# A layer norm moved from a stage of its own into the last recurrent sweep of a graph network

**Profile.** One profiled execution on the slowest core, in us unless ns is written; L12 is line 12 of the kernel. 1 busy time (PEld: TensorE's weight loads), 2 busy tenths in 40 slices (PEclk: granted clock), 3 DMA queues, 4 the chain that ended last, 5 costly groups with the idle time before them and its releaser, 6 DMA issues. The chain is left out here.

```text
span 18105.1 us, 293742 instructions
## 1 busy us (share of the span) xinstructions
PE 13363.7 (74%) x105838; PEld 9699.6 (54%) x105838; DVE 7286.3 (40%) x14618; ACT 6261.3 (35%) x17806; POOL 13289.3 (73%) x14083
## 2 busy tenths in 40 slices
PE   4777788888888888888888888888888333333333
PEld 4666566565565565655566565556566333333333
DVE  2111255554555455545555455545555222211111
ACT  0111245454454454444455445444455100000000
POOL 5777777776777677767777677767777677777777
PEclk9999999998999899989999899989999555555555
DMA  2333222222222222222222222222222111111111
GB/s 73 83 83 82 75 70 71 68 71 64 71 70 70 65 70 70 70 66 69 70 70 71 64 70 70 69 65 69 70 71 70 33 30 30 30 24 17 16 17 16
DMA packets 926392, 1085.22 MB, mean 60 GB/s; under 512 B 457883, under 2 KB 773734, under 8 KB 924966
## 3 DMA queue, kind: packets, MB, share of 16 engines
q1 hardware_dynamic: 452214, 731.96, 12.9%
q0 software_dynamic: 450144, 231.37, 9.6%
q10 hardware_dynamic: 22608, 102.90, 1.4%
HBM read 919.56 MB, written 145.58 MB: 59 GB/s over the span
## 5 line engine op out<-in xcount | busy, mean ns | idle before, releaser
L1075 POOL DMA_INDIRECT xg<-feat,src_idx x12504 | 11811.5, 945 | 4167.5 <-issue 3870.7
L1265 PE MATMUL bank<-xm,ehg 128*128 128x384 f32 x18756 | 7063.1, 537 | 1498.0 <-DVE xm L1106 1496.9
L1106 DVE SCALAR_TENSOR_TENSOR xm<-bank,rank_t,xg 128x384 f32<-128x384 f32 x9378 | 5425.6, 614 | 3134.6 <-DMA xg<-feat,src_idx 1911.3
L1265 PEld LDWEIGHTS bank<-xm,ehg 128*128 128x128 f32 x18756 | 3856.5, 210 | 4232.9 <-issue 1245.6
L1438 ACT ACTIVATE gb<-bank 128x384 f32<-128x384 f32 x9378 | 4602.3, 492 | 3373.7 <-PE bank L1265 3316.4
L1324 PE MATMUL bank<-xg,gb 128*128 128x32 f32 x6252 | 1390.0, 401 | 2529.0 <-DVE xg L1133 1282.7
L1324 PEld LDWEIGHTS bank<-xg,gb 128*128 128x128 f32 x6252 | 1356.9, 331 | 2576.0 <-issue 2218.7
L1075 POOL DMA_INDIRECT gb<-feat,src_idx x1563 | 1475.2, 944 | 563.9 <-issue 475.7
L1283 PE MATMUL bank<-gb,w 128*32 128x120 f32 x60288 | 1744.7, 268 | 7.8 <-ACT tp L1455 7.8
L1413 ACT ACTIVATE cp<-bank 128x32 f32<-128x32 f32 (+1 forms) x471 | 93.5, 198 | 4488.3 <-PE bank L1331 4473.2
L1446 ACT ACTIVATE sx<-bank 32x36 f32<-32x36 f32 (+1 forms) x3768 | 704.3, 187 | 2536.7 <-PE bank L1294 2503.0
(11 more groups left out here) (176 smaller groups left out, 5453.7 us busy)
## 6 DMA issues: line engine op xcount, KB each, us to landing
ehg<-ehid SPq DMA_DIRECT2D x942, 640.0 KB
xg<-feat,src_idx POOLq DMA_INDIRECT x12504
ehid<-ehg ACTq DMA_DIRECT2D x157, 640.0 KB, 3.0
eft<-in_ef_t SPq DMA_DIRECT2D x157, 160.0 KB, 3.1
ehg<-in_ef_e SPq DMA_DIRECT2D x157, 160.0 KB
gb<-feat,src_idx POOLq DMA_INDIRECT x1563
nodesum<-cp SPq DMA_DIRECT2D x1256, 16.0 KB
feat<-hcur SPq DMA_DIRECT2D x200, 62.5 KB
```

Source lines behind the costliest of these rows:

```text
L1075: pool.indirect_dma_start(out=xe[:, g % 4, j, 0:D], out_offset=None, in_=feat_in[:, :], in_offset=bass.IndirectOffsetOnAxis(ap=src_idx[:, ...
L1106: dve.scalar_tensor_tensor(xm[:, t % 4, :].rearrange("p (i w) -> p i w", w=W), ps[7][:, None, 0:W].to_broadcast([128, D, W]), rank_t[:, t: ...
L1265: pe.matmul(ps[t % 3][:, 0:D * W], lhsT=ehg[:, b, KF * j:KF * j + KF], rhs=xm[:, t % 4, :], start=True, stop=True).then_inc(e_pt, 1)
```

**Old kernel.**

- median time: 18109.13 us
- profiled execution: 18106.61 us, span 18105.1 us
- busy: TensorE / GpSimd / VectorE / ScalarE: 13363.7 / 13289.3 / 7286.3 / 6261.3 us
- gathers of GpSimd, L1075 to `xg`: 12504, mean 945 ns; mostly 0.30 us between two
- tiles of VectorE, L1106 to `xm`: 9378, mean 614 ns
- products of TensorE, L1265: 18756 instructions, mean 537 ns
- ScalarE's copies out of PSUM, L1438: 9378, mean 492 ns
- VectorE, 125x128 elements, L1209 in the last recurrent sweep: mean 303 ns
- ScalarE's table loads at the sigmoid, L1482, in the whole run: 3, one for each pair of sweeps

**Computes.**

```python
h = relu(layernorm(x)); x = x + L0(h)            # mean over neighbours
h = relu(layernorm(x))
out = hid = relu(h @ lin0.T + b)                 # L1
w_e = (relu(e_feat @ en1.T + b1) @ en2.T + b2).reshape(-1, 32, 32)
for _ in range(6):
    msg = einsum('ei,eio->eo', out[src], w_e)
    m = relu(segment_sum(msg, dst) + conv_bias)
    out = hid = gru_cell(m, hid)                 # sigmoid, sigmoid, tanh
x = x + out
h = relu(layernorm(x)); x = x + L2(h)            # relu(h[src] + e_feat), summed, + (1 + eps) h
h = relu(layernorm(x)); x = x + L3(h)            # weighted sum over edges
```

**Modification.** The loop runs two pairs; the last two sweeps stand behind it, and the last one is a variant with `last_step_of_layer=True`. In it each chunk, after its update, is added to `xcur`, centred, squared and summed in the same step of VectorE (`centre`), ScalarE takes the square root at the end of that step, and VectorE scales and clips in the step after (`scaled`). The chunk is stored eight steps after its start and no longer six. The block between the sweeps is dropped, and `eps_sb` gets its 1.0 in the first block.

```diff
-        def dense_sweep(kind, feat_in, feat_out):
+        def dense_sweep(kind, feat_in, feat_out, last_step_of_layer=False):
...
+            normed = kind == 1 and last_step_of_layer
+            if normed:
+                store_at = 8
+            n_from_scalar, n_to_scalar = (3, 2) if normed else (2, 1)
...
                         c = chunk_at(s, 4)
                         if c is not None:
                             b, hc, tc = c % 2, in_chunk(hcur, c), in_chunk(tmp, c)
-                            dve.wait_ge(n_av, 2 * c + 2)
+                            dve.wait_ge(n_av, n_from_scalar * c + 2)
                             link(dve.tensor_tensor(tc, hc, c_hn[:, b, :, :], ALU.subtract))
                             link(dve.tensor_tensor(tc, tc, c_rz[:, b, :, D:2 * D], ALU.mult))
-                            dve.tensor_tensor(hc, tc, c_hn[:, b, :, :], ALU.add).then_inc(n_hs, 1)
+                            if normed:
+                                link(dve.tensor_tensor(hc, tc, c_hn[:, b, :, :], ALU.add))
+                                link(dve.tensor_tensor(in_chunk(xcur, c), in_chunk(xcur, c), hc, ALU.add))
+                                centre(c)
+                            else:
+                                dve.tensor_tensor(hc, tc, c_hn[:, b, :, :], ALU.add).then_inc(n_hs, 1)
+                        c = chunk_at(s, 5) if normed else None
+                        if c is not None:
+                            dve.wait_ge(n_av, n_from_scalar * c + 3)
+                            scaled(c)
+                            dve.tensor_scalar(in_chunk(hcur, c), in_chunk(hcur, c), 0.0, None, ALU.max).then_inc(n_hs, 1)
...
+                            c = chunk_at(s, 4) if normed else None
+                            if c is not None:
+                                cs_ = slice(CB * c, CB * c + CB)
+                                act.wait_ge(n_va, n_to_scalar * c + 2)
+                                act.activation(rstd[:, cs_], rstd[:, cs_], ACT.Sqrt, bias=ln_eps[:, 0:1], scale=1.0 / D
+                                               ).then_inc(n_av, 1)
...
-            with nc.Fori(0, STEPS // 2, hint_back_edge=True) as _pair:
+            with nc.Fori(0, STEPS // 2 - 1, hint_back_edge=True) as _pair:
                 dense_sweep(1, feat2, feat)
                 dense_sweep(1, feat, feat2)
-
-            with nc.Block() as block:
-                @block.vector
-                def _(dve):
-                    link = Chain(dve, m_ch)
-                    link(dve.tensor_tensor(xcur[:, :, :], xcur[:, :, :], hcur[:, :, :], ALU.add))
...
-                    norm(dve, link, 1)
...
-                @block.scalar
-                def _(act):
-                    root(act, 1)
...
-                    store_whole(sp, feat2, 1)
-            close(node_sems)
+            dense_sweep(1, feat2, feat)
+            dense_sweep(1, feat, feat2, last_step_of_layer=True)
             dense_sweep(2, feat2, feat)
             dense_sweep(3, feat, None)
```

More of the change, by code:

```diff
@@ L1201, in node_stage1 @@
                             dve.wait_ge(n_mc, c + 1)
-                            dve.wait_ge(n_av, 2 * c + 1)
+                            dve.wait_ge(n_av, n_from_scalar * c + 1)
                             link(dve.tensor_tensor(c_hn[:, b, :, :], c_rz[:, b, :, 0:D], c_hn[:, b, :, :], ALU.mult))
@@ L1484, in node_functions @@
                             if c is not None:
-                                act.wait_ge(n_va, c + 1)
+                                act.wait_ge(n_va, n_to_scalar * c + 1)
                                 act.activation(c_hn[:, c % 2, :, :], c_hn[:, c % 2, :, :], ACT.Tanh).then_inc(n_av, 1)
+                            c = chunk_at(s, 4) if normed else None
[4 more added lines that the diff above has]
+                                               ).then_inc(n_av, 1)
                     for s in range(last_step + 1):
@@ L1536, in _ @@
                     dve.tensor_tensor(bias_ih[:, 0:2 * D], bias_ih[:, 0:2 * D], bias_hh[:, 0:2 * D], ALU.add)
+                    dve.tensor_scalar(eps_sb[:, :], eps_sb[:, :], 1.0, None, ALU.add)
                     norm(dve, link, 1)
@@ L1566, in bass_gnn @@
             dense_sweep(0, feat, feat2)
-            with nc.Fori(0, STEPS // 2, hint_back_edge=True) as _pair:
+            with nc.Fori(0, STEPS // 2 - 1, hint_back_edge=True) as _pair:
                 dense_sweep(1, feat2, feat)
                 dense_sweep(1, feat, feat2)
-            with nc.Block() as block:
-                @block.vector
-                def _(dve):
-                    link = Chain(dve, m_ch)
-                    link(dve.tensor_tensor(xcur[:, :, :], xcur[:, :, :], hcur[:, :, :], ALU.add))
-                    link(dve.tensor_scalar(eps_sb[:, :], eps_sb[:, :], 1.0, None, ALU.add))
-                    norm(dve, link, 1)
-                    dve.memset(mean[:, 0:1], 0.0).then_inc(m_st, 1)
-                @block.scalar
-                def _(act):
-                    root(act, 1)
-                @block.sync
-                def _(sp):
-                    store_whole(sp, feat2, 1)
-            close(node_sems)
+            dense_sweep(1, feat2, feat)
+            dense_sweep(1, feat, feat2, last_step_of_layer=True)
             dense_sweep(2, feat2, feat)
```

**Effect.** The edit cost 0.58% of the run time.

The changed kernel took 18220.31 us (median of 4 runs, 18217.31 to 18225.78) against 18108.43 us before (4 runs, 18106.76 to 18142.97): 112 us slower, ratio 1.0058 with a 95% interval of 1.004 to 1.0075.

The account below looks back on a forecast made before the run. GpSimd paces the sixth sweep before; after the change TensorE falls behind and ends it. 113 + 7 - 49.6 = 70 us slower, so 18178 us, 8 times in 10 between 18085 and 18245; slower by over 0.2% 0.68.

Parts of the forecast that it names:

- GpSimd sets the pace: Sixth recurrent sweep: gathers never wait for a slot; a group of ten tiles takes 12.5 us, six groups 75.0 us.
- 3.8 us of slack per chunk: Sixth sweep: TensorE's lead over GpSimd's gathering, from 71.9 against 75.0 us (six groups) and 81.8 against 87.5 (seven).
- The stage that goes: Boundary behind the sixth sweep: GpSimd's 86.2 us there against an average of 36.6 elsewhere; removal saves 49.6 us.
- 7 us of longer tail: End of the sixth sweep: the last chunk's tail adds about 7 us.
- The norm adds 8.7 us per chunk: Sixth sweep: added wait, VectorE operations and table loads, less some 0.4 us; 4.9 over the slack, 113 us over 23 chunks.
- the extra stop with the six operations: Each chunk: one more wait, for the square root, 4.8 us; six small VectorE operations ahead of a group, about 1.7 us.
- Two loads, 1.28 us each: Each chunk, ScalarE: square root and sigmoid alternate, so two table loads stretch two waits, 2.6 us together.

**Why the prediction was right, and which term was too small.**

I had forecast 18178 us, within 18085 to 18245, and slower with a chance of 0.68; it took 18220 us, 112 us more than before instead of 70.

The main cause: the norm inside the sweep gives every chunk of nodes one more stop of VectorE for ScalarE (the square root) and two table loads of ScalarE, and with them TensorE falls behind GpSimd's gathers, which had set the sweep's pace. The sixth sweep grew from 1992.7 to 2147.9 us. With the loads taken away (a tanh in place of the root) and the scaling put one step later, so that nobody waits for it, the kernel took 18073.3 us instead of 18220.3; with only the loads gone 18146.3, with only the wait gone 18125.7. Either of the two is enough to eat up the gain, and the full loss needs both.

Point by point:

- **GpSimd sets the pace, and TensorE has some 3.8 us of slack per chunk.** In kind this held. After the change GpSimd waited 133.7 us for TensorE in the sweep; with loads and wait gone 4.6 us, and the norm's own operations, 1.7 us per chunk ahead of a group, then cost only 4.5 us in the whole kernel. The runs bound the slack and do not measure it: these 1.7 us per chunk fit into it, and together with the wait alone, without the loads, they did not.
- **The stage that goes is worth 49.6 us, less 7 us of longer tail.** The net, 42.6 us, held to a few us, and partly by luck, as both terms were too large. The tail grew by 3.0 us: from the transposition of the last chunk to VectorE's last operation it was 7.5 us before (14104.61 to 14112.15) and 10.5 after (14255.45 to 14265.94). The removal gave 42 us: from VectorE's last operation to the next gather the seam fell from 46.0 to 3.9 us, and the same change without any norm took 18068.8 us, 42 us less than before. I had set GpSimd's wait of 86.2 us at this boundary against an average of 36.6 us at five others, but two of these lead into and out of the recurrent layer (30.6 and 20.9 us), and the three between recurrent sweeps took 43.0 to 44.3. With the stage dropped and no norm in the sweep GpSimd waited 44.77 us here, too, 41.5 us less than before:

```profile
14118.69 0.94 POOL L1079 DMA_INDIRECT xg<-feat,src_idx  x1 [44.77 <-POOLq L139]
```

- **The norm adds 8.7 us per chunk, 113 us in the sweep.** This step failed, in size and not in kind. From VectorE's first node operation of the first chunk to that of the 24th the sweep took 1785.4 us before (12309.01 to 14094.40) and 1939.7 after (12305.67 to 14245.36): over these 23 chunks 154.3 us more, where I had 113. A chunk of six groups took 81.92 us, and I had reckoned 71.9 before the change: 10.0 us more instead of 8.7, which makes some 30 of the missing 41 us. The rest lies in single longer chunks and was not followed further.
- **Which terms were too small.** With the loads taken away the chunk took 78.52 us. So the loads were worth 3.4 us per chunk, where I had 2.6, and the extra stop with the six operations 6.6 us over the 71.9, where I had 6.1.
- **What I had left out there is TensorE's clock.** Behind the root twenty matmuls took 9.03 us, at a mean granted clock of 0.73; with the load taken away they took 8.16 us, at 0.81. Behind the sigmoid, where the stop had grown just as much, they took 8.30 us with the load and 8.38 without, so the length of the stop does not explain it. In the whole sweep TensorE was busy for 1734.1 us before and 1757.2 after with the same 15618 instructions, 23 us more, and for 1714.9 us with loads and wait gone. So slower matmuls are the smaller part of the loss; their exact share of the 112 us was not isolated.
- **Two loads, 1.28 us each.** Both the load's own time and its place were right: each lengthened one stop by 1.4 us (4.33 instead of 2.91, 4.29 instead of 2.88). The Trainium skill ("ScalarE: Activation LUTs", What ACT_TABLE_LOAD costs) states 1283 ns for a load and a drain of about 1380 ns with it. The trace has the 1.28 us, but from the end of the copy ahead of it to the start of the root only 1.31 us passed (13028.20 to 13029.51), so no such drain shows here. With a tanh there and no load, the activation began 0.12 us before the copy's end (13080.53 against 13080.65), so that a load cost 1.43 us.
- **My first reading of the experiments failed in one place.** I expected the later scaling alone to bring 18080 us, because the root's load would be out of everybody's way. It took 18125.7: ScalarE serves TensorE's tiles too, and the load in its stream stopped TensorE for 0.92 us per chunk, 22 times in that sweep.

**What to carry to other kernels.**

Work that is hidden between the groups of a pipeline costs little by its busy time and much by its stops: count how often one in-order engine has to wait for another's last act of the step, and compare the stop, with loads and clock, with the slack of the engine behind, measured in a stretch with and one without a stop. Ask for a result of another engine one step later than it could be ready; and put a function of another table into such a stream only if its loads, twice per chunk, fit too. The Trainium skill ("ScalarE: Activation LUTs", Rules for kernel authors) says to group functions by table set; here the loads cost 52 us with the wait gone and 74 us with the wait in place. No kernel that still computes the norm in the sweep was faster than before: 18073 us was reached only with a tanh in the root's place, and a root that needs no second table was not tried. The clean-up stage that looked wasteful did all nodes with one load and one root, and cost 42 us.

**What the runs showed of the hardware.**

TensorE's granted clock in single stretches of the changed kernel (us; busy time of PE, PEld, DVE, ACT, POOL; granted clock; DMA):

```profile
13015.40:13018.40 3.00, 3.00 (x5) 1.79 (x6) 2.00 (x5) 0.56 (x2) 2.09 (x4) 0.50 0.26 92
13018.40:13020.00 1.60, 1.60 (x5) 0.78 (x5) 1.03 (x2) 0.91 (x2) 1.30 (x2) 0.73 0.13 19
13020.00:13024.00 4.00, 4.00 (x16) 2.41 (x14) 2.25 (x5) 2.95 (x7) 1.34 (x2) 1.00 0.06 9
...
13066.60:13073.20 6.60, 6.60 (x22) 3.95 (x23) 4.92 (x10) 4.41 (x9) 5.08 (x6) 1.00 0.42 118
```

At 13015.40 TensorE comes from 4.90 us of idleness and runs for 3 us at 0.50, the level of 1.2 GHz; the next 1.6 us have a mean of 0.73, and from 13020.00 it has 1.00, the level of 2.4 GHz, again. At 13066.55 it comes from 1.11 us and has 1.00 at once. So a stop is paid for twice, in idle time and in slow matmuls behind it. The second payment does not follow from the length of the stop alone. In the changed kernel with the norm left out of the sweep, TensorE's timeline has the same stop of 2.91 us with slow matmuls behind it and without:

```profile
13099.00 8.28 PE L1279 MATMUL bank<-xm,ehg 128*128 128x384 f32 x20 [2.91 <-DVE xm L1110]
13113.63 9.49 PE L1279 MATMUL bank<-xm,ehg 128*128 128x384 f32 x20 [3.06 <-DVE xm L1110]
...
13189.55 6.69 PE L1279 MATMUL bank<-xm,ehg 128*128 128x384 f32 x20 [2.91 <-DVE xm L1110]
```

Twenty matmuls of one shape take 6.69, 8.28 or 9.49 us after stops of 2.91, 2.91 and 3.06 us, at mean granted clocks of 1.00, 0.80 and 0.70. So a price read from one such stop can be off by 1 to 3 us; the forecast's term per chunk was off by 1.3.
